# Start of a graph-attention kernel: x^T of batch 0 in two loads, G by column halves, the first y tiles in another order

### Which function is being tuned?

```python
x: (8, 1024, 256)   adj: (1024, 1024) of 0 and 1   Wq, Wk, Wv: (256, 256)
q = einsum('bnd,ed->bne', x, Wq)
k = einsum('bnd,ed->bne', x, Wk)
v = einsum('bnd,ed->bne', x, Wv)
rel = adj.T[None] * einsum('bnd,bmd->bnm', q, k)
rel = rel / norm(rel, axis=2, keepdims=True)
out = layernorm(x + einsum('bnm,bmd->bnd', rel, v), axis=-1)
```

### Which lines change?

The four loads of x^T of batch 0 (256 KB, rows of 2 KB) become two loads of 512 KB with rows of 4 KB, each with one semaphore. TensorE makes the first column half of G for both k-tiles before the second. In `first_y` all six products of tile 0 come before the six of tile 1. ScalarE splits G's second half after piece 2 of x^T instead of ahead of piece 1. The low parts of pieces 0 and 1 are made on VectorE and those of 2 and 3 on GpSimd; before, VectorE made 0 and 2, GpSimd 1 and 3.

```diff
@@ -137,7 +137,6 @@
         wv_in = sem("wv_in")
         adj_in = [sem(f"adj_in{m}") for m in range(MT)]
         raw_in = [sem(f"raw_in{i}") for i in range(2)]
-        xt0_in = [sem(f"xt0_in{i}") for i in range(2)]
         x_in = [sem(f"x_in{h}") for h in range(2)]
         stored = [sem(f"stored{h}") for h in range(2)]
 
@@ -244,9 +243,7 @@
             for e in range(KT):
                 sp.dma_start(wqk_sb[:, e, :, :], wqk[:, e, :, :]).then_inc(wqk_in[e], 16)
             for c in range(2):
-                for d in range(KT):
-                    sp.dma_start(raw_xt(2 * c + d), xT_rows[c * P:(c + 1) * P, d * HALF:(d + 1) * HALF]
-                                 ).then_inc(raw_in[c] if d else xt0_in[c], 16)
+                load_xt(c, 0)
 
             sp.wait_ge(raw_in[0], 16)
             load_adj(0)
@@ -308,15 +305,15 @@
 
             pe.wait_ge(zeros_done, 1)
             keep_warm(WARM)
-            for e in range(KT):
-                pe.wait_ge(wqk_in[e], 16)
-                for c in range(2):
+            for c in range(2):
+                for e in range(KT):
+                    if c == 0:
+                        pe.wait_ge(wqk_in[e], 16)
                     for dt in range(KT):
 
                         last = mm(g_bank(c)[:, dt, :], wqk_sb[:, e, 0, dt * P:(dt + 1) * P],
                                   wqk_sb[:, e, 1, c * P:(c + 1) * P], e == 0 and dt == 0, e == KT - 1, True)
-                    if e == KT - 1:
-                        last.then_inc(g_done, 1)
+                last.then_inc(g_done, 1)
 
             def wait_bank(order):
 
@@ -334,21 +331,20 @@
                 part(0, 0, g_hi, xh, start=True)
                 pe.wait_ge(g_lo_done, 1)
                 part(0, 0, g_lo, xh)
-                pe.wait_ge(g_hi_done, 2)
-                part(1, 0, g_hi, xh, start=True)
                 pe.wait_ge(xt_hi_done, 2)
                 part(0, 1, g_hi, xh)
                 part(0, 1, g_lo, xh)
-                part(1, 1, g_hi, xh)
                 pe.wait_ge(xt0_lo_done[0], 1)
                 part(0, 0, g_hi, xl)
-                part(1, 0, g_hi, xl)
+                pe.wait_ge(xt0_lo_done[1], 1)
+                part(0, 1, g_hi, xl, stop=True).then_inc(tile_full, 1)
+                pe.wait_ge(g_hi_done, 2)
+                for d in range(KT):
+                    part(1, d, g_hi, xh, start=d == 0)
+                    part(1, d, g_hi, xl)
                 pe.wait_ge(g_lo_done, 2)
                 part(1, 0, g_lo, xh)
-                part(1, 1, g_lo, xh)
-                pe.wait_ge(xt0_lo_done[1], 1)
-                part(0, 1, g_hi, xl, stop=True).then_inc(tile_full, 1)
-                part(1, 1, g_hi, xl, stop=True).then_inc(tile_full, 1)
+                part(1, 1, g_lo, xh, stop=True).then_inc(tile_full, 1)
 
             def project_y(w, kw, e):
                 c = kw % 2
@@ -519,15 +515,21 @@
             def to_hi(dst, src):
                 return nc.scalar.activation(dst, src, ACT.Copy)
 
-            for c in range(2):
+
+            def split_xt0(i):
+                act.wait_ge(raw_in[i // KT], 16)
+                to_hi(xt_piece(xt_hi[0], i), raw_xt(i)).then_inc(xt_hi_done, 1)
+
+            def split_g(c):
                 act.wait_ge(g_done, c + 1)
                 to_hi(g_half(g_hi, c), g_bank(c)).then_inc(g_hi_done, 1)
 
-            for i in range(1, 2 * KT):
-                if i == 1:
-                    act.wait_ge(xt_hi_done, 1)
-                act.wait_ge(raw_in[i // KT] if i % KT else xt0_in[i // KT], 16)
-                to_hi(xt_piece(xt_hi[0], i), raw_xt(i)).then_inc(xt_hi_done, 1)
+            split_g(0)
+            act.wait_ge(xt_hi_done, 1)
+            split_xt0(1)
+            split_xt0(2)
+            split_g(1)
+            split_xt0(3)
 
             def split_xt(u, k, i):
 
@@ -770,7 +772,7 @@
                 inverse_deviation(u, k, 0, 2, u + 1)
                 inverse_deviation(u, k, 2, 4, u + 2)
 
-            for i in (1, 3):
+            for i in (KT, KT + 1):
                 pool.wait_ge(xt_hi_done, i + 1)
                 nc.gpsimd.tensor_tensor(xt_piece(xt_lo[0], i), raw_xt(i), xt_piece(xt_hi[0], i).bitcast(F32),
                                         ALU.subtract).then_inc(xt0_lo_done[i], 1)
@@ -793,12 +795,12 @@
                 dve.wait_ge(xt_hi_done, i + 1)
                 to_lo(xt_piece(xt_lo[0], i), raw_xt(i), xt_piece(xt_hi[0], i)).then_inc(xt0_lo_done[i], 1)
 
-            dve.wait_ge(xt0_in[0], 16)
+            dve.wait_ge(raw_in[0], 16)
             nc.vector.tensor_copy(xt_piece(xt_hi[0], 0), raw_xt(0)).then_inc(xt_hi_done, 1)
             g_split(0)
             xt0_split(0)
+            xt0_split(1)
             g_split(1)
-            xt0_split(2)
 
             def mask(u, k, j):
                 if at(u, 0):
```

### What did one profiled run look like?

One profiled execution on the slowest core, in us unless ns is written; L12 is line 12 of the kernel. 1 busy time (PEld: TensorE's weight loads), 2 busy tenths in 40 slices (PEclk: granted clock), 3 DMA queues, 4 the chain that ended last, 5 costly groups with the idle time before them and its releaser, 6 DMA issues.

```text
span 455.0 us, 7324 instructions
## 1 busy us (share of the span) xinstructions
PE 447.3 (98%) x2184; PEld 377.3 (83%) x2184; DVE 298.6 (66%) x697; ACT 239.0 (53%) x451; POOL 256.1 (56%) x213
## 2 busy tenths in 40 slices
PE   8999999999999999999999999999999999999994
PEld 7888888888888888888888888888888888888994
DVE  3756757576675766758577575766748577575874
ACT  4745446465563735645465454654556455463643
POOL 2684557655474563746547464673647735574542
PEclk9999999999999999999999999999999999999998
DMA  7920103304041131411213121131402304020022
GB/s 242 409 111 1 48 1 121 112 1 138 0 169 65 45 95 46 138 46 48 91 46 138 46 95 43 47 137 46 134 4 92 115 23 138 1 71 24 0 94 93
DMA packets 11251, 37.72 MB, mean 83 GB/s; under 512 B 1248, under 2 KB 1760, under 8 KB 11232
## 3 DMA queue, kind: packets, MB, share of 16 engines
q1 hardware_dynamic: 11088, 37.36, 23.9%
q10 hardware_dynamic: 144, 0.13, 0.1%
HBM read 29.10 MB, written 8.39 MB: 82 GB/s over the span
## 4 chain that ended last, share of the span: by engine, by line
PE 98%; DMA 1%; DVE 0%; issue 0%; POOLq 0%; POOL 0%; ACT 0%
PE ring L302 49%; PE zt L302 39%; PE fin L302 10%; DMA wqk_sb<-wqk 1%; POOLq L86 0%; POOL rstd L694 0%; ACT xo L670 0%; DVE xo L871 0%; DVE stats L881 0%; DVE meanvar L887 0%; DVE var_eps L891 0%; DVE shift L903 0%
## 5 line engine op out<-in xcount | busy, mean ns | idle before, releaser
L702 POOL TENSOR_TENSOR sqsum<-sqsum,sq 128x512 f32<-128x512 f32 x112 | 145.5, 1299 | 164.9 <-ACT sq L574 164.6
L520 ACT ACTIVATE rel_hi<-ring 128x512 fp32r<-128x512 f32 x128 | 76.6, 598 | 191.1 <-DVE ring L808 191.0
L784 DVE TENSOR_TENSOR rel_lo<-ring,rel_hi 128x512 fp32r<-128x512 f32 x128 | 88.4, 691 | 103.1 <-ACT sq L574 94.6
L808 DVE TENSOR_TENSOR ring<-ring,adj_sb 128x512 f32<-128x512 f32 x128 | 88.6, 692 | 32.2 <-PE ring L302 29.9
L302 PE MATMUL zt<-rel_hi,xn_hi 128*128 128x512 f32 (+1 forms) x272 | 103.2, 379 | 0.0
L302 PE MATMUL zt<-rel_hi,xn_lo 128*128 128x512 f32 (+1 forms) x272 | 102.5, 377 | 0.0
L302 PE MATMUL zt<-rel_lo,xn_hi 128*128 128x512 f32 (+1 forms) x272 | 102.5, 377 | 0.0
L302 PE MATMUL ring<-y_hi,xt_hi 128*128 128x512 f32 x256 | 100.0, 391 | 0.0
L302 PE MATMUL ring<-y_lo,xt_hi 128*128 128x512 f32 x256 | 99.9, 390 | 0.0
L302 PE MATMUL ring<-y_hi,xt_lo 128*128 128x512 f32 x256 | 99.6, 389 | 0.0
L574 ACT ACTIVATE sq<-ring 128x512 f32<-128x512 f32 x112 | 66.6, 595 | 0.0
(11 more groups left out here) (56 smaller groups left out, 472.1 us busy)
## 6 DMA issues: line engine op xcount, KB each, us to landing
xo<-x SPq DMA_DIRECT2D x16, 512.0 KB, 3.4
out<-xo SPq DMA_DIRECT2D x15, 512.0 KB, 2.6
raw<-xT SPq DMA_DIRECT2D x14, 512.0 KB, 4.0
raw<-x SPq DMA_DIRECT2D x14, 512.0 KB, 3.5
adj_sb<-adj SPq DMA_DIRECT2D x8, 512.0 KB, 8.7
raw<-xT SPq DMA_DIRECT2D x4, 256.0 KB, 5.0
wqk_sb<-wqk SPq DMA_DIRECT2D x2, 256.0 KB, 2.7
out<-xo SPq DMA_DIRECT2D x3, 128.0 KB, 1.9
```

What stands on the lines that cost most here:

```text
L520: return nc.scalar.activation(dst, src, ACT.Copy)
L702: nc.gpsimd.tensor_tensor(sqsum[h][:, :], sqsum[h][:, :], sq[(ADDS * h + j - 1) % 2][:, :], ALU.add).then_inc(added, 1)
L784: return nc.vector.tensor_tensor(dst, src, hi.bitcast(F32), ALU.subtract)
L808: nc.vector.tensor_tensor(t, t, adj_sb[:, j, (k % 2) * HALF:(k % 2 + 1) * HALF], ALU.mult).then_inc(masked, 1)
```

### How long did it take before?

| | before |
|---|---|
| median of 3 runs | 456.08 us (455.92 to 456.74) |
| profiled execution, its own time | 457.21 us |
| span of the profiled execution | 455.0 us |
| granted TensorE clock, mean | 0.996 of full speed |
| PE busy | 447.3 us (98% of the span) |
| PE's share of the chain that ended last | 98% |
| DVE, ACT, POOL busy | 298.6, 239.0, 256.1 us |

### What happened to the run time?

The edit hardly moved the run time (+0.33%).

The changed kernel took 457.94 us (median of 18 runs, 456.83 to 460.12); the kernel before, run beside it, took 456.94 us (18 runs, 455.92 to 457.50). The ratio is 1.0033, with a 95% interval of 1.0025 to 1.0041: about 1.5 us slower. The medians alone differ by 1.00 us, the means by 1.55 us (458.37 against 456.82), because the 18 runs lie in two groups: twelve at 456.8 to 458.4 us (median 457.89) and six at 459.1 to 460.1 us (median 459.35). The profiled execution is of the lower group: 457.92 us, span 455.7 us, 0.7 us more than the span of before.

What follows compares the result with a forecast made beforehand. TensorE's start of `project_y`, set by x^T, was the bound: 6.6 + 1.44 + 0.68 + 0.4 = 9.1, then 1.6 and 0.1 gave 10.8 us, 0.45 later than before. Forecast 456.5 us, range 455.8 to 457.3.

Steps and rivals of the forecast that it cites:

- Where the change acts: TensorE after the start: busy 98% of the span, never idle, so only the start of `project_y` (10.35 us before) counts.
- What the sooner half of G is worth: TensorE's start: G's sooner half waits for x^T and buys nothing; gain bounded by 0.6 us, 0.13%.
- When x^T lands: Start of VectorE's work: one load delivers both pieces between 6.0 and 7.07 us, taken as 6.6.
- The bound: Latest landing of the x^T load: 7.07 us, when the second 256 KB of the same rows were in before.
- The stretched low part: VectorE's low part of piece 1: 0.68 us, plus 0.4 because GpSimd starts its own low parts during it.
- The other side: x^T lands at 7.07, low part stretched by 0.76: end 1.25 us later, 457.3 us; slower by over 0.2%: chance 0.23.

### Why was the prediction wrong?

The main cause of the measured 0.33% is the late landing of the two loads of whole 4 KB rows: they were complete 7.29 to 8.31 us after the start in four traces, the half-row loads at 6.54 to 7.05 in three. With the four half-row loads put back and all else of the change kept, the kernel took 456.82 us, ratio 0.9998 [0.9988, 1.0007]; with only the two loads put into the kernel before, it took 457.80 us, ratio 1.0017 [1.0008, 1.0027]. So the loads are needed for all of the loss, and by themselves bring about half of it. Most of the rest is the group of slower runs, which appeared with the loads and the new order together and is treated under the clock below.

- **Where the change acts: right.** The forecast held that TensorE has no slack after the start, so that the change is worth what it does to the moment at which the first two y tiles are finished. That moment moved by 0.97 us (10.35 to 11.32), and the last product of the kernel by 0.70.
- **What the sooner half of G is worth (forecast: nothing, as it waits for x^T): right.** G's first half was split at 5.67 us, and x^T only came at 7.58. With the four loads back, the new order began the products behind the first two y tiles (`project_y`) 0.18 us sooner (10.17 against 10.35), of which 0.10 is x^T itself (first copy at 6.27 against 6.37), and the time was that of the kernel before. G itself did not keep TensorE until about 7.0 us in each execution, as the forecast had it: it ended at 6.37 us with the four loads back, at 6.75 in the changed kernel and at 7.19 in the kernel before. For the changed kernel this decides nothing, as x^T came later still.
- **When x^T lands: this step failed.** The forecast took the single load to be complete between 6.0 and 7.07 us, 6.6 as the likeliest, because both half loads were in by 7.07. It came at 7.58 in the profiled execution and at 8.34 in another of the same kernel. The bound assumed that one load of the same bytes cannot end later than two. That the wait covers both halves is not the reason: four half-row loads with the wait for both had x^T at 6.64 us and a ratio of 0.9998. Most of the load is early; of its 16 parts the median landed at 6.15 us, but the last at 7.56. The Trainium skill, "DMA: Bandwidth & Descriptors", section "Why a DMA increments its semaphore by 16 and not by 1", says that up to 16 engines finish a transfer independently and that only the full count means that all data have landed; the trace agrees, with 2.4 us from the first part (5.16) to the last (7.56). The Trainium skill, "Perfetto Trace Analysis", section "DMA Optimizations", advises going from 2 KB to 4 KB for throughput and names splitting as a way to let work start sooner; here, at the start of the program, the larger pieces ended later, and the measurement decides for this place.
- **The stretched low part: mis-sized.** The forecast added 0.4 us because GpSimd would work beside VectorE's second low part. The two low parts took 1.28 us together, unstretched: piece 2 came late as well, and GpSimd began at 9.61 us, when VectorE had finished at 9.54. The chain from first copy to `project_y` took 3.74 us, against 4.2 forecast (from 6.6 to 10.8). So two errors partly cancelled: the load was 0.98 us later than assumed and the chain behind it about 0.46 shorter, and `project_y` missed by 0.52 (11.32 against 10.8). With the landing as measured and this term left out, the forecast's sum would have been 7.58 (load) + 1.44 (first copy to the end of the first low part) + 0.68 (second low part) + 1.6 (seven products) + 0.1 (hand-over) = 11.4 us; 11.32 was measured.
- **The clock: not in the forecast.** Six of the 18 runs took 1.46 us more than the median of the other twelve (459.35 against 457.89). A profiled execution of the same kernel that took 460.42 us shows one such run: TensorE idle for 1.79 us until 8.91, then from about 10.75 to a little after 14 us a granted clock of 0.50 (1.2 GHz), which cost 1.6 us. The mean granted clocks of the 18 runs fit: 0.994 to 0.995 in the six, 0.996 to 0.999 in the twelve (a stretch like the traced one, 3.4 us at 0.50 of 458, lowers the mean by 0.004). Of the 1.5 us of the ratio, the delay alone is then 0.95 (457.89 - 456.94) and the extra of a third of the runs 0.49 (1.46 x 6 / 18); that it is the lower clock in all six was not traced. The Trainium skill, "TensorE: Matmul & The Clock Gate", section "HAM oscillation — how this bites in real kernels", describes waits for a DMA after which the array runs at the half clock; the trace of the execution of 460.42 us agrees, with a wait of 1.79 us.
- **The reference.** The forecast began from 456.08 us, the median of three runs. Over 18 runs the kernel before took 456.94, 0.86 more, which accounts for part of the miss in microseconds. The forecast's shift of 0.45 us was to be within 0.2%; 0.33% was measured. The other side had been named at 457.3 us, 1.25 us later, with the load at 7.07; its own terms add up to 1.30 us.

What stays open: why one or two parts of a whole-row load came 0.5 to 1.5 us behind the others at this point of the program, and whether the length of the rows, the size of the loads or their number is the price. Whole rows in four loads of 256 KB to 64 partitions each were late too (first copy at 7.35 us, ratio 1.0039), but these loads were issued about 0.3 us later, which would be enough to explain their landing. That the idle time brings on the low clock rests on one trace and on the groups of runs. With matmuls on zeros in part of the gap no run exceeded 458.68 us, but there were eight; with the two loads in the old order (idle 0.98 us) none of ten exceeded 458.40. A long wait alone does not suffice: with whole rows in four loads TensorE waited for 1.62 us, and the granted clock stayed at 1.00 behind it. In that trace and the other three with a late load and no fall, the higher clock had come at 5.1 to 6.3 us, while G was being made (the clock records of the traces and the spacing of G's products agree on this); in the one with a fall it came at 7.3 us, after G was done. Whether that or the longer wait decides is not shown. And one of the seven runs with whole rows in four loads took 459.66 us at a mean granted clock of 0.998, which leaves no room for such a stretch; so the clock does not account for every run above 459 us.

### What carries over to other kernels?

The load that feeds the first work is judged by when its last part lands. Where the start of a program waits on a load, measure that landing for the form you mean to use, and do not bound it by other loads of the same bytes. A gap on TensorE early in the kernel can cost twice: once as idle time and, in some executions, again as a stretch at the lower clock after work has resumed; so look at the spread of the runs as well as at one trace.

### What had not been expected of the hardware

The clock fell only after TensorE had been working again for some 1.8 us (resumed at 8.91 us, fell at about 10.75), and it stayed low for more than 3 us of dense matmuls. The mean granted clock of a run does not tell these executions by itself: with the four loads put back, runs at 0.995 took 456.74 to 457.08 us, and the mean also covers the last microseconds, when TensorE has no work left (granted clock 0.67 from 450 us to the end in the profiled run of that kernel). And 16 parts of one load, issued together, landed up to 3.0 us apart (5.28 to 8.31 us, in the second profiled execution of the changed kernel).

TensorE also began at the lower clock in every trace, by the spacing of its products, although the clock column of the profile shows 1.00 there. The products of G start 0.21 us apart at first and 0.11 us apart later; the switch comes at 5.2 us with the four loads put back, at 6.0 us in the changed kernel, and not before the end of G in the kernel before. So the same 16 products took 2.81, 3.19 and 3.78 us in these traces, and the time for which TensorE stands still for x^T depends on this as well as on the load.
